# Experts' output bank emptied into a second buffer, and three reorderings ahead of the experts

### What is the reference?

```python
mod = (_silu(c) @ wmod).reshape(c.shape[0], 6, 1, -1)
sa, ca, ga, sb, cb, gb = (mod[:, i] for i in range(6))
ga = (2 * (ga >= 0) - 1) * jnp.maximum(jnp.abs(ga), 0.25)
gb = (2 * (gb >= 0) - 1) * jnp.maximum(jnp.abs(gb), 0.25)
h = _layernorm(x) * (1 + ca) + sa
x = x + ga * attn(h)
h = _layernorm(x) * (1 + cb) + sb
x = x + gb * ffn(h)

# attn: xn = rms-normed h, scaled; y = outputs * sigmoid(g_out) @ W_out + residual
#   K = sigmoid(xn @ W_K);  u, g_in, g_out = split(xn @ W_ugg, 3);  u = u * sigmoid(g_in) * (1 - K)
#   outputs[t] = K[t-1] * outputs[t-1] + u[t]           (associative scan)
# ffn: top 2 of softmax(x @ Wg + bg), weights normed;
#   output += gelu(x @ W1[e] + b1[e]) @ W2[e] + b2[e], times the token's weight for e
```

### Which lines change?

The experts' result bank is emptied into a new buffer `ytmp`, and the signal `y_taken` tells TensorE then that the bank is free. The token numbers get a buffer `tokn`, filled in the hidden loop. Each half has its own counter of landed scatters (`y_sent0`, `y_sent1`); VectorE waits for the half's last scatter, copies its tokens and scales it from `ytmp` into `ysb`, and signals each half. GpSimd waits for the landings before its next issue and no longer behind its last one. The positions of padding rows (`pads_where`) are worked out inside the first tile.

In the mixing part the guards on the modulation rows come before VectorE's statistics of group 1, GpSimd gates the output weights before it modulates group 1, the statistics and scaling of group 2 come later, and the last group's last projection comes before group 6's logits. The names of the counters follow in the engines' lists.

```diff
@@ -151,6 +151,8 @@
             hh = sb(p2, "hh", [128, NF, TE], F32R)
             hl = sb(p2, "hl", [128, NF, TE], F32R)
             ysb = sb(p2, "ysb", [128, 2, D])
+            ytmp = sb(p2, "ytmp", [128, 2, D])
+            tokn = sb(p2, "tokn", [128, 2], I32)
             b1T = sb(p2, "b1T", [128, E * NF])
 
         x2f = x2b[:, :, :, :].rearrange("p a j d -> p (a j d)")
...
@@ -496,8 +498,8 @@
 
             for g in range(NG):
                 if g == 0:
+                    gate_wout(0)
                     ln1_modulate(1)
-                    gate_wout(0)
                 gate_h(g)
                 if g == 1:
                     token_columns()
...
@@ -537,10 +539,9 @@
 
             def add(j):
                 e.indirect_dma_start(out=out_rows, out_offset=bass.IndirectOffsetOnAxis(ap=tokb[:, j:j + 1], axis=0),
-                                     in_=ysb[:, j, :], in_offset=None, compute_op=ALU.add).then_inc(S["y_sent"], 16)
-
-            e.sem_inc(S["y_free"], 1)
-            e.reg_mov(rl["y_ready"], 1)
+                                     in_=ysb[:, j, :], in_offset=None, compute_op=ALU.add)\
+                    .then_inc(S["y_sent1" if j else "y_sent0"], 16)
+
             e.wait_ge(S["x2_stored0"], 16 * (NG // 2))
             e.wait_ge(S["x2_stored1"], 16 * (NG // 2))
             e.reg_mov(rl["meta_copied"], 1)
...
@@ -560,16 +561,24 @@
                         for q in range(5, 8):
                             split_low(e, n + 1, q)
                     due("y_ready", 1)
+                    if not (first and n == 0):
+                        due("y_sent0", 0)
+                        due("y_sent1", 0)
                     add(0)
+                    if parts == 2:
+                        due("y_ready", 1)
                     gather()
-                    due("y_sent", 16)
                     if parts == 2:
+                        due("y_sent0", 16)
                         add(1)
-                        due("y_sent", 16)
-                    e.sem_inc(S["y_free"], 1)
+                        e.reg_add(rl["y_sent1"], rl["y_sent1"], 16)
+                    else:
+                        e.reg_add(rl["y_sent0"], rl["y_sent0"], 16)
 
                 tiles(e, ks, n, tile)
             due("gb_loaded", 32)
+            due("y_sent0", 0)
+            due("y_sent1", 0)
 
         def act_program(e):
             def weights_high(part, k):
...
@@ -676,7 +685,6 @@
                 gate_out(g, 1)
                 if g == 0:
                     ln1_square(1)
-                    ln1_scale(2)
                 elif g + 1 < NG:
                     ln1_xn(g + 1)
                 gates_in(g, 2)
...
@@ -685,6 +693,7 @@
                 gate_out(g, 2)
                 if g == 0:
                     ln1_xn(1)
+                    ln1_scale(2)
                 else:
                     ln2_scale(g - 1)
                 gates_in(g, 3)
...
@@ -859,8 +868,8 @@
                     turn_h2(g - 1)
                 project(g, 2)
             g = NG - 1
+            project(g, 3)
             logits(g - 1)
-            project(g, 3)
             turn_h2(g)
             rank(g - 1)
             logits(g)
...
@@ -897,7 +906,7 @@
 
                 def layer2(f, parts):
                     if f == 0:
-                        due("y_ready", 1)
+                        due("y_taken", 1)
                     due("hidden_low", 1)
                     for j in range(parts):
                         for t, (a, b) in enumerate(((hh, w2h), (hh, w2l), (hl, w2h))):
...
@@ -1140,22 +1149,20 @@
             xn_low(0)
             for g in range(NG):
                 if g == 0:
+                    mod_guards()
                     weave(ln1_stats(1))
                 elif g + 2 < NG:
                     weave(ln1_stats(g + 2), ln1_norm(g + 1))
                 elif g + 1 < NG:
                     weave(ln1_norm(g + 1))
                 recur(g, 0)
-                if g == 0:
-                    mod_guards()
-                    weave(ln1_stats(2))
                 if g >= 1:
                     add_y(g - 1)
                 if g >= 2:
                     weave(top2(g - 2))
                 recur(g, 1)
                 if g == 0:
-                    weave(ln1_norm(1))
+                    weave(ln1_norm(1), ln1_stats(2))
                 weave(*([ln2_stats(g - 1)] if g >= 1 else []), *([place(g - 2), gate_weights(g - 2)] if g >= 2 else []))
                 if g == 2:
                     pads()
...
@@ -1204,11 +1211,11 @@
                 e.tensor_copy(xm[:, :, :], xin[:, :, D:DW]).then_inc(S["meta_copied"], 1)
 
             e.sem_inc(S["hidden_low"], 2)
-            e.sem_inc(S["y_ready"], 1)
+            e.sem_inc(S["y_taken"], 1)
+            e.reg_mov(rl["y_taken"], 1)
             ks = []
             part()
             columns()
-            pads_where()
             for n in range(E):
                 if n == 0:
                     e.wait_ge(S["b2_loaded"], 16)
...
@@ -1222,6 +1229,7 @@
                         3: lambda: e.tensor_tensor(c_, b, xm[:, :, 0:2], ALU.mult),
                         4: lambda: e.tensor_reduce(wB[:, :], c_, AX, ALU.add),
                         5: lambda: e.tensor_scalar(nom[:, :], nom[:, :], float(TE), None, ALU.add),
+                        6: lambda: e.tensor_copy(tokn[:, :], xm[:, :, 4].bitcast(I32)),
                     }
                     if first:
                         mark(e.tensor_scalar(nom[:, :], nom0, float(n * CAP), None, ALU.add))
...
@@ -1237,6 +1245,8 @@
                             mark(small[f]())
                         if first and n == 0 and f == 4:
                             ks.extend(counts_of(e))
+                        if first and n == 0 and f == NF - 1:
+                            pads_where()
                         if first and n + 1 < E:
                             if f < 4:
                                 split_high(e, n + 1, f)
...
@@ -1246,19 +1256,20 @@
                         split_low(e, n + 1, 4)
                     due("dve_c", 1)
                     part()
-                    due("y_free", 1)
-                    mark(e.tensor_copy(tokb[:, :], xm[:, :, 4].bitcast(I32)))
-                    due("dve_c", 1)
                     due("gb_loaded", 32)
                     columns()
                     due("layer2_done", NF)
-                    mark(e.tensor_tensor(ysb[:, 0:parts, :], yb[0][:, 0:parts * D].rearrange("p (j d) -> p j d", j=parts),
-                                         bc(b2b[:, n, :], parts), ALU.add))
-                    due("dve_c", 1)
+                    e.tensor_tensor(ytmp[:, 0:parts, :], yb[0][:, 0:parts * D].rearrange("p (j d) -> p j d", j=parts),
+                                    bc(b2b[:, n, :], parts), ALU.add).then_inc(S["y_taken"], 1)
+                    due("y_taken", 1)
                     for j in range(parts):
-                        i = e.scalar_tensor_tensor(ysb[:, j, :], ysb[:, j, :], wB[:, j:j + 1], gbr[:, j, :],
-                                                   ALU.mult, ALU.mult)
-                    i.then_inc(S["y_ready"], 1)
+                        sent = "y_sent1" if j else "y_sent0"
+                        if not (first and n == 0):
+                            due(sent, 16)
+                        mark(e.tensor_copy(tokb[:, j:j + 1], tokn[:, j:j + 1]))
+                        due("dve_c", 1)
+                        e.scalar_tensor_tensor(ysb[:, j, :], ytmp[:, j, :], wB[:, j:j + 1], gbr[:, j, :],
+                                               ALU.mult, ALU.mult).then_inc(S["y_ready"], 1)
 
                 tile(True, 2)
                 more_tiles(e, ks, n, tile)
```

More of the change, by code:

```diff
@@ L44 @@
     "raw_loaded0", "raw_loaded1", "split_high1", "split_high2", "split_low1", "split_low2", "rows_loaded",
-    "rows_turned", "rows_high", "rows_low", "layer1_done", "gelu_done", "hidden_low", "layer2_done", "y_ready",
-    "y_sent", "y_free", "dve_a", "dve_b", "dve_c", "act_own", "pool_own",
+    "rows_turned", "rows_high", "rows_low", "layer1_done", "gelu_done", "hidden_low", "layer2_done", "y_taken",
+    "y_ready", "y_sent0", "y_sent1", "dve_a", "dve_b", "dve_c", "act_own", "pool_own",
 )
@@ L525, in pool_program @@
             send(g, 1)
-            rl, due = counter(e, "pool", ("y_ready", "meta_copied", "y_sent", "gb_loaded"))
+            rl, due = counter(e, "pool", ("y_ready", "meta_copied", "y_sent0", "y_sent1", "gb_loaded"))
             e.wait_ge(S["counts_ready"], 2)
@@ L869, in pe_program @@
             e.matmul(yb[1][:, 0:E], ones[:, :], csum[:, :], start=True, stop=True).then_inc(S["total_counted"], 1)
-            rl, due = counter(e, "pe", ("gelu_done", "hidden_low", "y_ready", "rows_loaded", "rows_low"))
+            rl, due = counter(e, "pe", ("gelu_done", "hidden_low", "y_taken", "rows_loaded", "rows_low"))
             def turn():
@@ L1186, in dve_program @@
             counts()
```

(2 more changed lines are left out.)

### What did one profiled run look like?

The page is one execution under the profiler, slowest core; times in us unless marked ns, Lnnn a source line. Parts: engine busy times, 40 slices in busy tenths (PEclk is TensorE's granted clock), DMA queues, the critical chain, the costliest instruction groups (busy, mean ns, idle before and its releaser), DMA issues.

```text
span 829.7 us, 16986 instructions
## 1 busy us (share of the span) xinstructions
PE 717.6 (86%) x4850; PEld 660.5 (80%) x4850; DVE 565.9 (68%) x1725; ACT 405.1 (49%) x1024; POOL 406.2 (49%) x312
## 2 busy tenths in 40 slices
PE   4669999898899993479999899979889989979992
PEld 2558888787678872379999899979889979979992
DVE  6898899998989776755554755537666456485561
ACT  6425545444443432146655555636555555555650
POOL 1255527683835635555434544435455544544443
PEclk9869999999989997579999999999999989999996
DMA  7081011220202015333436344545443542524432
GB/s 281 2 280 52 16 36 66 77 101 6 75 7 72 26 53 198 126 102 67 67 66 164 54 72 68 116 103 165 110 105 63 114 114 50 122 53 64 72 71 40
DMA packets 50164, 72.55 MB, mean 87 GB/s; under 512 B 5792, under 2 KB 41964, under 8 KB 49968
## 3 DMA queue, kind: packets, MB, share of 16 engines
q0 software_dynamic: 16480, 27.28, 17.8%
q1 hardware_dynamic: 33616, 44.46, 17.2%
HBM read 48.85 MB, written 22.87 MB: 86 GB/s over the span
## 4 chain that ended last, share of the span: by engine, by line
PE 36%; DVE 22%; DMA 18%; issue 13%; POOL 6%; ACT 2%; another core or an unknown queue 1%; DVEq 1%; POOLq 0%; SPq 0%; ACTq 0%
DMA out_x<-ysb,tokb 17%; PE mm L750 14%; PE yb L904 7%; PE mm L894 7%; PE yb L775 5%; POOL gbr L534 3%; DVE ysb L1255 2%; POOL out_x L539 2%; DVE ob L999 2%; DVE ysb L1259 1%; DVE nt L931 1%; DVE rt L1033 1%; DVE SL L233 1%; DVE mm L996 1%
## 5 line engine op out<-in xcount | busy, mean ns | idle before, releaser
L727 ACT ACTIVATE h<-mm,b1T 128x256 f32<-128x256 f32 (+1 forms) x288 | 134.6, 467 | 199.2 <-PE mm L894 112.5
L539 POOL DMA_INDIRECT out_x<-ysb,tokb x68 | 110.5, 1625 | 205.9 <-DVE ysb L1259 157.2
L1232 DVE TENSOR_TENSOR hl<-h,hh 128x256 fp32r<-128x256 f32 (+1 forms) x288 | 122.4, 428 | 125.4 <-ACT hh L728 97.9
L904 PE MATMUL yb<-SH,hh 128*128 128x256 f32 x544 | 160.1, 294 | 29.2 <-DVE hl L1232 29.1
L894 PE MATMUL mm<-fh,SH 128*128 128x256 f32 x576 | 165.2, 287 | 8.4 <-DVE fl L1199 6.9
L894 PE MATMUL mm<-fl,SH 128*128 128x256 f32 x576 | 163.8, 284 | 0.0
L894 PE MATMUL mm<-fh,SL 128*128 128x256 f32 x576 | 163.5, 284 | 0.0
L904 PE MATMUL yb<-SL,hh 128*128 128x256 f32 x544 | 155.4, 286 | 0.0
L904 PE MATMUL yb<-SH,hl 128*128 128x256 f32 x544 | 155.0, 285 | 0.0
L728 ACT ACTIVATE hh<-mm,b1T 128x256 fp32r<-128x256 f32 (+1 forms) x288 | 134.0, 465 | 0.0
L904 PEld LDWEIGHTS yb<-SH,hh 128*128 128x128 f32 x544 | 105.2, 193 | 32.0 <-DVE hl L1232 32.0
(11 more groups left out here) (205 smaller groups left out, 1191.4 us busy)
## 6 DMA issues: line engine op xcount, KB each, us to landing
xin<-disp_x SPq DMA_DIRECT2D x74, 132.0 KB
wraw<-in_L_ffn_W SPq DMA_DIRECT2D x8, 1024.0 KB
h2all<-in_L_ffn_W SPq DMA_DIRECT2D x8, 1024.0 KB
xb<-in_L_attn_x SPq DMA_DIRECT2D x8, 512.0 KB, 7.1
out_x<-x2b SPq DMA_DIRECT2D x8, 512.0 KB, 3.0
mb<-mod_rows SPq DMA_DIRECT2D x3, 768.0 KB, 6.2
wraw<-in_L_attn_W_ugg SPq DMA_DIRECT2D x1, 1536.0 KB, 10.1
gbr<-mod_rows,xm POOLq DMA_INDIRECT x74
```

Of the source, the lines that this page charges most:

```text
L539: e.indirect_dma_start(out=out_rows, out_offset=bass.IndirectOffsetOnAxis(ap=tokb[:, j:j + 1], axis=0), in_=ysb[:, j, :], in_offset=None, ...
L727: e.activation(h32[:, f % 2, c_], mm[f % 4][:, c_], ACT.Gelu_apprx_tanh, bias=bias)
L904: i = e.matmul(yb[0][:, j * D:(j + 1) * D], a[:, f, j * 128:(j + 1) * 128], b[:, f, :], start=(f == 0 and j == 0 and t == 0), stop=(f == N ...
L1232: e.tensor_tensor(hl[:, f, w_], h32[:, f % 2, w_], hh[:, f, w_].bitcast(F32), ALU.subtract)\
```

### What were the times without the change?

| what | value |
|---|---|
| median of 3 runs | 828.49 us (826.09 to 829.99) |
| the profiled execution's own time | 831.49 us |
| its span | 829.7 us |
| busy: TensorE, its weight loads, VectorE, ScalarE, GpSimd | 717.6, 660.5, 565.9, 405.1, 406.2 us |
| chain of work that ended last, by engine | PE 36%, DVE 22%, DMA 18%, issue 13%, POOL 6%, ACT 2% |
| largest line of that chain | DMA `out_x<-ysb,tokb`, 17% of the span |

### What happened to the run time?

The kernel now needs 3.3% less time.

The changed kernel takes 802.12 us (median of 4 runs, 800.63 to 803.22) against 829.24 us (median of 4 runs, 826.09 to 832.20). The ratio is 0.9672, with a 95% interval of 0.9632 to 0.9712: faster by 27 us. That lies inside the forecast range of 778 to 807 us, but 11 us above the forecast 791 us.

The account below looks back on a forecast made before the run. The scatter loop, 14.0 us a tile, was taken to bound the experts' part, falling to about 11.6 us beside TensorE's 11.75. Gains of 28 + 3 + 5 + 1.5 = 37.5 us gave 791 us, range 778 to 807 us.

Parts of the forecast that it names:

- The mechanism in the experts' part: Experts' part: scatter loop, 14.0 us a tile, sets the pace; without emptying and most scaling it falls to about 11.6 us.
- 31 us were forecast: Gain in the experts' part: 28 us from a faster tile pace plus 3 us from the first tiles and the tail.
- The step that failed: Experts' part: two nearly equal loops with jitter put a tile at 12.1 to 12.2 us, for a gain of 28 us.
- 6.5 us were forecast: Gain ahead of the experts: 5 us from earlier guards and weight gating, 1.5 us from the last projection.
- the front: Start of the mixing part: earlier guards and gating save 5 us of TensorE's 12.8 us wait for gated output weights.
- the projection ahead of the logits: End of the mixing part: the last projection no longer stands behind 1.68 us of logits, worth 1.5 us.
- The sum of 37.5 us: Whole kernel: total forecast gain, 28 + 3 + 5 + 1.5 us, giving 791 us.
- The way to the other side: Experts' part: scatters stretch by 2.4 us, VectorE delays the hidden layer, late first recurrence costs 5 us: 833 us; slower 0.03.
- VectorE held up in the hidden layer: Experts' part, within the 833 us case: VectorE, now at two waits per tile, delays the hidden layer; no separate size given.

### Why the forecast of 791 us was near, and where its sum was off

The change saves 27 us (829.24 to 802.12 us), by two causes of nearly equal size. With the reorderings ahead of the experts alone the kernel took 814.93 us against 828.21 us, 13.3 us less. With the second buffer for the experts' result alone it took 816.21 us, 12.0 us less.

**The mechanism in the experts' part was right.** The forecast said that the loop of scatter, second scatter, emptying and scaling takes 14.0 us a tile and sets the pace over TensorE's 11.75 us, and that with a second buffer it falls to about 11.6 us. After the change the scatters, 17% of the chain of work that ended last before, have left it, VectorE's 50.1 us of waits for their landing are gone, and undisturbed tiles run at 11.72 us. The 14.0 us were one of the long rounds, though: of the 35 intervals between two emptyings of the bank before the change, 14 were at most 11.8 us already, and in those there was little to gain.

**The size of its gain was wrong: 31 us were forecast, and 12 us came.** The step that failed is the one that counted every tile at 12.1 to 12.2 us. It looked at the two loops and at jitter, and not at what GpSimd does beside VectorE at the start of an expert. There GpSimd makes three of the low halves of the next expert's weights, 3.75 us in a row. Under the old bank the scatter loop set the pace, and that work cost less: once it held a VectorE instruction for 4.93 us, otherwise for at most 1.8 us. With the loop gone, in six tiles one VectorE instruction of the hidden loop is held until the three are done: an operation on 128x2 numbers that takes 0.16 us elsewhere takes 4.35 us. Those tiles take 13.9 to 15.4 us, five of six longer than before the change. A second cost comes behind the stalls: the granted clock falls below its upper level in five of the six (0.68 over 5.3 us in one tile).

That GpSimd's three subtractions are the cause, and that most of their cost is new with the change, is shown by four kernels, all with the mixing part reordered. Moving the three subtractions to VectorE, with nothing left out, saves 24.9 us under the new bank (802.12 to 777.20 us) and 7.8 us under the old one (814.93 to 807.13 us). With the subtractions on VectorE the new bank is worth 29.9 us, almost the forecast 31 us; with them on GpSimd 12.8 us. So about 17 us of the gain went there (14 us if each kernel is set against the runs of the kernel before that were taken with it). Between the first and the last emptying of the bank the move took 15.7 us of TensorE's idle time and 8.9 us of its busy time away, the latter for the same operations at a higher granted clock.

The Trainium skill's page "SBUF — State Buffer", section "Who interferes with whom", says that an operation with two inputs in SBUF contends with a GpSimd instruction that reads SBUF, and that copies and operations of a tensor with a scalar can contend where they run in a mode that uses both ports. The operations held here (one with a scalar, and subtractions of two SBUF tiles) are of these kinds; in which mode the one with a scalar ran, no run here shows.

**The mixing part was mis-sized the other way: 6.5 us were forecast, 13.3 us came.** The forecast took 5 us of TensorE's 12.8 us wait for the gated output weights, since the first recurrence would come later. It came only 0.75 us later, and the guards in front of it are shorter than they were. Before, they ran beside two GpSimd multiplications, and the longest of them ended when those did. VectorE's order of time before (start us, us), then GpSimd's:

```profile
33.52 2.95 DVE L971 SCALAR_TENSOR_TENSOR x2b<-x2b 4x256 f32<-4x256 f32 x2
36.40 2.62 DVE L972 TENSOR_SCALAR x2b<-x2b 4x256 f32<-4x256 f32 x2
```

```profile
33.55 2.64 POOL L459 TENSOR_TENSOR hb<-hb,mb 128x1024 f32<-128x1024 f32 x1 [27.13 <-ACT hb L589]
36.27 2.40 POOL L460 TENSOR_TENSOR hb<-hb,mb 128x1024 f32<-128x1024 f32 x1
```

The same two after, when GpSimd's next multiplication starts only at 32.71 us:

```profile
23.61 0.74 DVE L980 SCALAR_TENSOR_TENSOR x2b<-x2b 4x256 f32<-4x256 f32 x2
24.28 0.48 DVE L981 TENSOR_SCALAR x2b<-x2b 4x256 f32<-4x256 f32 x2
```

All guards take 2.6 us there (23.20 to 25.83) and took 7.0 us before (33.11 to 40.09). Group 1's first recurrence stands 10.0 us earlier and those of groups 1 to 4 that follow 11.6 to 12.1 us, so the front gave some 11.7 us rather than 5 us, and at the last recurrence 12.2 us of it still stood. The last residual stands 14.6 us earlier: the projection ahead of the logits gave 2.4 us against 1.5 us. These shares within the mixing part are read from two traces; only their sum was measured by a run. The later computing of the padding positions was worth nothing that shows: with it put back the kernel took 801.59 us in one run.

**The two errors cancel in part, and that is luck.** The experts' part gave 19 us less than forecast and the mixing part 7 us more. The sum of 37.5 us stood against 27 us measured; the two parts measured alone add up to 25.3 us. Had the mixing part brought only its forecast 6.5 us, the time would be about 809 us by these figures (an estimate), above 807 us, the upper end of the forecast range.

**The way to the other side** that the forecast named, scatters stretched by their neighbours and a time of 833 us, did not come: the scatters are off the chain. What came was VectorE held up in the hidden layer, which the forecast named too, but for its waits on the scatters and not for GpSimd.

### What carries over to other kernels?

When a loop that sets the pace is taken away, list what the other engines do in the same stretch, GpSimd's tensor operations beside VectorE's above all: what the old wait hid then stands in the new critical loop. In VectorE's order of time, an instruction on a few numbers that takes microseconds is the sign; look at what GpSimd ran until the moment it ended. Moving 3.75 us of work for each expert from GpSimd to a VectorE with time to spare was worth 24.9 us beside the second buffer and 7.8 us without it: the two changes bring far more together than apart.

### What was not expected of the hardware?

A VectorE operation on 128x2 numbers that starts 0.57 us before GpSimd's first subtraction ends with the third (538.60 to 542.95 us against 539.17 to 542.92 us), though each of the three is an instruction of its own. So a held instruction can wait out a whole run of GpSimd instructions. It does not always: in the kernel before, VectorE got in between the same three (VectorE, then GpSimd).

```profile
465.17 0.68 DVE L233 TENSOR_TENSOR SL<-wraw,SH 128x512 fp32r<-128x512 f32 x1
467.20 1.77 DVE L233 TENSOR_TENSOR SL<-wraw,SH 128x512 fp32r<-128x512 f32 x1
468.90 1.50 DVE L1232 TENSOR_TENSOR hl<-h,hh 128x256 fp32r<-128x256 f32 x1
```

```profile
465.33 4.79 POOL L233 TENSOR_TENSOR SL<-wraw,SH 128x512 fp32r<-128x512 f32 x3
```

Over all the runs, each of the 22 holds of over 4 us beside these subtractions starts 0.2 to 0.6 us before the first of the three, and the instructions that start behind it take at most 1.8 us. An early start is not enough, as the line at 465.17 us shows. What decides stays open. The guards, on 4 of 128 partitions, ran long in the same way beside GpSimd's multiplications of full tiles: two pairs that take 1.2 us alone took 5.5 us from the first's start to the second's end.
